# A decoder layer on eight cores: prologue steps regrouped, biases moved to ScalarE, weight passes of 1,024 columns

## The chip, the cores and the metric

The kernel runs on one Trainium2 chip, on 8 cores at once. Each core computes 128 of the 1,024 rows of the result and shares nothing with the others. Each core has a matrix engine (TensorE, PE in the views; PEld is its weight load), a vector engine (VectorE, DVE), an activation engine (ScalarE, ACT), a general engine (GpSimd, POOL) and a queue that issues transfers (SyncE, SP). The time of a run is the device time of the slowest core, in microseconds (us). The traced core is the slowest one of a profiled execution, here core 3.

## The reference, cut to what matters

```python
# 1. a selective state-space block, then residual and layer norm
proj = einsum('blh,eh->bel', x, Win);  hs, gate = proj[:, :512], proj[:, 512:]
hs = silu(causal_conv4(hs, Wconv) + bconv)
dt_in, Bm, Cm = split(einsum('bdl,pd->blp', hs, Wx))        # 128, 16, 16
dt = softplus(einsum('blr,dr->bld', dt_in, Wdt) + bdt)
dA = exp(-exp(A_log) * dt);  dBu = dt * Bm * hs
h_t = dA_t * h_(t-1) + dBu_t                                # 16 states for each of 512 channels
y = (sum_n h * Cm + hs * D) * silu(gate)
x = layernorm(x + y @ Wout.T)
# 2. a cross term with the context, then residual and layer norm
q, k = ctx @ Wq.T + bq, ctx @ Wk.T + bk
x = layernorm(x + einsum('bln,bmn->blm', x, softmax(q @ k.T)))
# 3. a feed-forward block with quantised weights and activations
weight_quant(w): s = 1 / clip(mean(abs(w)), 1e-5); w -> clip(round(w * s), -1, 1) / s
x = layernorm(x + bitlinear(silu(bitlinear(x, W1)), W2))
```

## The kernel before

A core holds 256 time steps (128 earlier ones for the state, 128 of its own). The 512 channels lie in four chunks of 128 partitions. The program has a prologue, a scan stage of 32 steps and a tail.

**Prologue.** PE projects the four chunks (`proj`, order 0, 3, 1, 2). For chunks 0 to 2 ACT applies the first tap of the convolution (`first_tap`) and DVE adds the three others (`earlier_taps`); POOL does chunk 3. ACT's `silu` gives `hs`. PE forms `xdt` (the input of `dt`) and `bc` (the rows of B and C); DVE copies them out. PE multiplies by `wdt` (`dt_proj`), in three parts: chunk 0, chunk 1, and chunks 2 and 3 together, and ACT takes the softplus of each part, with the copy of the transposed B and C rows (`read_bcT`) after the first. Those rows go to memory and come back broadcast over partitions, as `Cb` (C) and `Bb` (the last pair of B); both transfers are issued by SP. ACT then loads the table of the exponential.

**Scan stage.** A step handles two states of one chunk: 32 steps, eight for each chunk. For each step ACT writes `decay` (two exponentials, `decays`), PE writes the input terms into one of four banks (`input_terms`), DVE runs the recurrence over 512 columns (`scan_states`, result `h`), POOL multiplies by C (`apply_c`, result `hc`) and PE sums it into `y` (`sum_y`). In the last pair of each chunk (steps 7, 15, 23 and 31) POOL writes the input terms to `ub` instead of PE. `u` is `dt * hs` of a chunk (`dt_times_hs`); PE transposes it (`u_transpose`).

**The order of everything else** is set by hand. A loop over slots 0 to 35 runs in each engine's program; in slot s ACT computes the decays of step s, PE the input terms of step s and the sum of step s - 4, DVE the scan of step s - 1. The tables `PE_AT`, `ACT_AT`, `POOL_AT` and `DVE_AT` name the slot in which each other piece follows: the gate, the transposes of `u`, queries and keys (`qk`), the energy and its softmax (`nmax`, `ex`), the gated outputs `z`, and the quantisation of the weights. That has these pieces: the absolute sum of w1 on DVE (`abs_w1`, four passes) and of w2 on ACT (`abs_w2`, four passes of 512 columns), the sum over partitions on PE (`sum_weights`), the mean and its inverse on DVE (`weight_mean`, `winv`), and on ACT a scaling and a sign pass over each weight (`scale_weights`, `sign_weights`), each in four passes of 512 columns. Each engine works through its own program strictly in order and waits at semaphores. The eight banks of PE's output memory are used in turn by the names listed in `BANK_USES`; a name may be written when the one ahead of it was read.

**Tail.** After step 31 DVE makes the last product with C, PE sums it, and a single chain runs through two norms, the quantised feed-forward block and the store. ACT does the four sign passes of w2 there, behind a table load and ahead of the copy of `qT`.

## Time and profile before

| | |
|---|---|
| time, median of 3 runs | 82.88 us (82.79 to 83.21) |
| profiled execution | 82.95 us; span of its slowest core (3) 81.2 us |
| spans of cores 0 to 7 | 80.0, 80.2, 78.3, 81.2, 80.1, 79.3, 80.6, 79.8 us |
| granted clock of cores 0 to 7 | 0.991, 0.984, 0.986, 1.000, 0.985, 0.998, 0.996, 0.991 |
| busy on core 3, of 81.2 us | PE 70.2, PEld 55.6, DVE 61.7, ACT 59.2, POOL 45.0 |
| chain that ended last, by engine | ACT 33%, DMA 21%, PE 17%, DVE 15%, issue 5% |

The span is what the trace shows from the first to the last instruction of a core; 1.75 us of the profiled time lie around it. Four engines are busy for more than half of the span, and none is busy throughout, so the whole-span shares do not tell which one sets the time of a stage; that is read stage by stage. A row of a timeline gives the start, the time from the start of its first to the end of its last instruction, the engine, the line, output and input, the count, and in brackets the idle time ahead of it with what ended it. Successive instructions overlap a little: the distance from start to start is shorter than the duration.

### The profile page before, as it was taken

What the parts mean: (1) busy time and instruction counts of PE and PEld (TensorE: products, weight loads), DVE (VectorE), ACT (ScalarE), POOL (GpSimd) and SP (SyncE); (2) the same over time, 40 slices, a digit from 0 to 9 for tenths busy, and PEclk for the clock granted to TensorE, in tenths of its full rate; (3) what the DMA queues carried; (4) which work ended last, traced back from release to release, by engine and by line L of the source; (5) the groups of instructions that cost most, each with busy time, mean ns of one, the idle gap of its engine ahead of it and who ended that gap; (6) DMA issues with size and microseconds to landing.
All of it is one profiled execution on the core that took longest, in us unless ns stands there. A gap on an engine that the chain in (4) does not pass through costs nothing.

```text
span 81.2 us, 1231 instructions; the slowest of 8 cores (78.3 to 81.2 us)
## 1 busy us (share of the span) xinstructions
PE 70.2 (86%) x387; PEld 55.6 (69%) x387; DVE 61.7 (76%) x101; ACT 59.2 (73%) x128; POOL 45.0 (56%) x69
## 2 busy tenths in 40 slices
PE   4999499979998949999999999999999779698700
PEld 4977299858766828899898899988897454243400
DVE  1003584597899999999999999999999629649370
ACT  4247646579999909699999999999992089363630
POOL 3010896049958799646949589996698304000000
PEclk9999999999999999999999999999999999999999
DMA  1767999300999992000000000000000000000001
GB/s 5 237 179 143 297 304 326 145 9 0 88 290 274 379 384 85 0 4 0 0 0 4 8 0 0 0 0 0 0 0 0 0 8 0 0 0 0 0 0 65
DMA packets 3210, 6.56 MB, mean 81 GB/s; under 512 B 498, under 2 KB 1924, under 8 KB 2948
## 3 DMA queue, kind: packets, MB, share of 16 engines
q1 hardware_dynamic: 3060, 6.35, 27.0%
q10 hardware_dynamic: 144, 0.13, 0.5%
q8 instruction: 3, 0.05, 0.2%
q14 instruction: 3, 0.02, 0.1%
HBM read 6.34 MB, written 0.14 MB: 80 GB/s over the span
## 4 chain that ended last, share of the span: by engine, by line
ACT 33%; DMA 21%; PE 17%; DVE 15%; issue 5%; SPq 4%; POOL 2%; DVEq 0%; ACTq 0%
ACT decay L734 17%; DMA Bb<-b_rows 11%; DMA win<-in_win 8%; DVE h L1050 4%; ACT w2f L712 3%; ACT w1q L721 3%; SPq L279 3%; ACT w1f L712 2%; PE bank L351 2%; PE bank L463 2%; PE bank L361 2%; DMA c_rows<-bc_rows 2%; PE bank L483 2%; DVE hmax L1101 2%; POOL ub L883 2%
## 5 line engine op out<-in xcount | busy, mean ns | idle before, releaser
L1050 DVE TENSOR_TENSOR_SCAN h<-decay,bank 128x512 f32<-128x512 f32 x28 | 32.5, 1202 | 0.9 <-PE bank L463 0.7
L895 POOL TENSOR_TENSOR hc<-h,Cb 128x256 f32<-128x256 f32 x31 | 25.2, 826 | 7.8 <-DVE h L1050 6.6
L463 PE MATMUL bank<-diag_B,uT 128*128 128x256 f32 x112 | 28.6, 382 | 0.5 <-DVE uT L1016 0.5
L734 ACT ACTIVATE decay<-dt,negA 128x255 f32<-128x255 f32 x64 | 27.8, 501 | 0.0
L463 PEld LDWEIGHTS bank<-diag_B,uT 128*128 128x128 f32 x112 | 19.5, 190 | 2.5 <-DVE uT L1016 0.8
L483 PE MATMUL bank<-ident,hc 128*128 128x128 f32 x64 | 12.1, 277 | 1.7 <-POOL hc L895 1.5
L483 PEld LDWEIGHTS bank<-ident,hc 128*128 128x128 f32 x64 | 8.3, 141 | 4.8 <-POOL hc L895 2.3
L869 POOL TENSOR_TENSOR diag_B<-ident,bc 128x512 f32<-128x512 f32 x6 | 6.2, 1056 | 3.8 <-DVE diag_B L994 3.8
L492 PE MATMUL bank<-w1q,identb 128*128 128x512 bf16 x27 | 6.2, 379 | 0.0
L1050 DVE TENSOR_TENSOR_SCAN h<-decay,ub 128x512 f32<-128x512 f32 x4 | 5.9, 1482 | 0.0
L333 PE MATMUL bank<-xT,win 128*128 128x256 f32 x16 | 4.8, 450 | 1.2 <-DMA win<-in_win 1.1
L883 POOL TENSOR_TENSOR ub<-u,Bb 128x512 f32<-128x512 f32 x4 | 5.1, 1274 | 0.6 <-DMA Bb<-b_rows 0.6
L957 DVE SCALAR_TENSOR_TENSOR conv<-bank,vec,conv 128x255 f32<-128x255 f32 (+2 forms) x9 | 4.3, 481 | 1.3 <-ACT conv L641 0.9
L333 PEld LDWEIGHTS bank<-xT,win 128*128 128x128 f32 x16 | 3.3, 226 | 2.6 <-DMA win<-in_win 1.8
L320 PE MATMUL bank<-ones 128*128 128x128 f32 x16 | 3.8, 431 | 1.2 <-DVE ones L949 1.2
L492 PEld LDWEIGHTS bank<-w1q,identb 128*128 128x128 bf16 x27 | 2.6, 98 | 3.1
L320 PEld LDWEIGHTS bank<-ones 128*128 128x128 f32 x16 | 3.5, 330 | 1.2 <-DVE ones L949 1.2
L703 ACT ACTIVATE w2q<-w2f 128x512 bf16<-128x512 f32 x4 | 2.5, 620 | 1.9 <-DMA w2f<-in_w 1.9
L740 ACT ACTIVATE zT<-bank 128x128 f32<-128x128 f32 x4 | 1.1, 272 | 3.3 <-PE bank L512 3.3
L951 DVE TENSOR_SCALAR negA<-negA 128x64 f32<-128x64 f32 x1 | 0.2, 196 | 4.3 <-ACT negA L772 4.3
L911 POOL TENSOR_TENSOR std<-vareps,phalf 128x1 f32<-128x1 f32 x1 | 0.6, 568 | 4.5 <-DVE vareps L1082 4.5
L712 ACT ACTIVATE w2f<-w2f,winv 128x512 f32<-128x512 f32 x4 | 2.9, 729 | 0.0
(136 smaller groups left out, 110.7 us busy)
## 6 DMA issues: line engine op xcount, KB each, us to landing
w1f<-in_w SPq DMA_DIRECT2D x1, 1024.0 KB, 10.0
w2f<-in_w SPq DMA_DIRECT2D x1, 1024.0 KB, 11.1
Cb<-c_rows SPq DMA_DIRECT2D x1, 768.0 KB, 7.6
wing<-in_wing SPq DMA_DIRECT2D x1, 512.0 KB, 10.8
...
```

The source lines that it names most:

```text
L320: nc.tensor.matmul(bank("bc")[:, 0:P], ones[:, 0:P], ones[:, 0:P], start=True, stop=True)
L333: mm = nc.tensor.matmul(bank(name)[:, 0:T], win[:, c, k, :], xT[:, k, :], start=(k == 0), stop=(k == HK - 1))
L463: mm = nc.tensor.matmul(inputs(step).rearrange("p (j t) -> p j t", j=2)[:, :, half * M:(half + 1) * M], uT[:, c, half, :], diag_B[:, half, ...
L483: mm = nc.tensor.matmul(bank(f"y{c}")[:, 0:P], hc[:, step % HC_RING, j, :], ident[:, :], is_transpose=True, start=False, stop=(n + j == N ...
L492: nc.tensor.matmul(bank("q2T1"), identb[:, :], w1q[:, 0, 0:512], start=True, stop=True)
L712: nc.scalar.activation(w, w, ACT.Copy, scale=winv[:, which:which + 1], bias=ROUND).then_inc(wscaled_ready[which], 1)
L734: a = nc.scalar.activation(decay[:, step % DECAY_RING, j, 1:T], dt[:, c, 1:T], ACT.Exp, scale=negA[:, i:i + 1])
L869: nc.gpsimd.tensor_tensor(diag_B[:, :, n, :], ident[:, :].unsqueeze(1).unsqueeze(1).to_broadcast([P, 2, 2, P]), bc[:, :, n].unsqueeze(3).t ...
L883: nc.gpsimd.tensor_tensor(ub[:, turn % 2, :, :], u[:, c, :].unsqueeze(1).to_broadcast([P, 2, T]), Bb[:, POOL_PAIRS.index(n // 2), :, :], A ...
L895: nc.gpsimd.tensor_tensor(hc[:, step % HC_RING, :, :], h[:, step % H_RING, :, M:T], Cb[:, n:n + 2, :], ALU.mult).then_inc(hc_ready, 1)
L957: return nc.vector.scalar_tensor_tensor(out=conv[:, c, j:T], in0=bank(f"proj{c}")[:, 0:T - j], scalar=vec[:, V_CONV + c * K + K - 1 - j:V_ ...
L1050: nc.vector.tensor_tensor_scan(h[:, step % H_RING, :, :].rearrange("p j t -> p (j t)"), decay[:, step % DECAY_RING, :, :].rearrange("p j t ...
```

## The change

- Prologue: ACT's first tap of chunk 1 stands ahead of the first `silu`; DVE's cast of the identity moves behind the taps; the copy of B and C rows moves from ACT to DVE; `dt_proj` and the softplus work chunk by chunk, with `dt3` in the bank of `dt0`. `UT_PARTS` takes over the old parts for the transposes of `u`.
- ACT instead of DVE adds the biases of q and k (slot 12; the product itself moves from slot 8 to 9, the energy from 12 to 14).
- The absolute sum of w2 takes two passes of 1,024 columns on ACT, so PE's sum for w2 has two columns to add instead of four. Scaling and sign take two passes of 1,024 columns for each weight. The second scaling pass of w2 moves behind the scan stage.
- PE's sum for w1 moves from slot 11 to 4 and DVE's mean from slot 12 to 5; the scaling of w1 from slots 15 to 20 to slots 9 and 10. Steps of one chain that stood close (softmax sums, transposes of z, attention) stand one or two slots further apart.
- `u` of chunks 2 and 3 moves from slots 7 and 8 to 4 and 5, its transpose from 10 to 8. POOL's small step for w1 waits until the last scan is done.

On ACT, at the end of the prologue, these are the rows before: softplus of chunk 0, the copy of B and C rows, softplus of the others (`dt` is the result, bank6, bank4 and bank7 the projections), the table load and the first decays.

```order
L669 ACTIVATE dt<-bank6,vec 128x256
L681 COPY bc_rows<-bank1 32x256
L669 ACTIVATE dt<-bank4,vec 128x256
L669 ACTIVATE dt<-bank7,vec 128x256 x2
L787 ACT_TABLE_LOAD
L734 ACTIVATE decay<-dt,negA 128x255 x10
```

The same place of ACT after the change:

```order
L666 ACTIVATE dt<-bank6,vec 128x256
L666 ACTIVATE dt<-bank4,vec 128x256
L666 ACTIVATE dt<-bank7,vec 128x256
L666 ACTIVATE dt<-bank6,vec 128x256
L784 ACT_TABLE_LOAD
L733 ACTIVATE decay<-dt,negA 128x255 x10
```

The copy is gone from ACT, and chunk 2 no longer shares a bank, and so a wait, with chunk 3.

On DVE, from the last pass over w1 in slot 1 to the first mean, these are the rows before (`h` are scans, `g` the gate, `u`, `qk` and `wmean` as above):

```order
L1006 TENSOR_REDUCE wsum<-w1f 128x1
L1050 SCALAR_TENSOR_TENSOR h<-decay,bank 128x512 x5
L981 SCALAR_TENSOR_TENSOR g<-gth,bank 128x512
L1050 SCALAR_TENSOR_TENSOR h<-decay,bank 128x512
L1012 TENSOR_TENSOR u<-dt,hs 128x256
L1050 SCALAR_TENSOR_TENSOR h<-decay,ub 128x512
L1012 TENSOR_TENSOR u<-dt,hs 128x256
L1050 SCALAR_TENSOR_TENSOR h<-decay,bank 128x512
L999 TENSOR_SCALAR qk<-bank,vec 128x256
L1000 TENSOR_SCALAR qk<-bank,vec 128x256
L1050 SCALAR_TENSOR_TENSOR h<-decay,bank 128x512 x3
L1032 TENSOR_SCALAR wmean<-bank 128x1
```

The same stretch of DVE after the change:

```order
L1005 TENSOR_REDUCE wsum<-w1f 128x1
L1049 SCALAR_TENSOR_TENSOR h<-decay,bank 128x512 x3
L1011 TENSOR_TENSOR u<-dt,hs 128x256
L1049 SCALAR_TENSOR_TENSOR h<-decay,bank 128x512
L1031 TENSOR_SCALAR wmean<-bank 128x1
L1033 RECIPROCAL winv<-wmean 128x1
L1011 TENSOR_TENSOR u<-dt,hs 128x256
L1049 SCALAR_TENSOR_TENSOR h<-decay,bank 128x512
L982 SCALAR_TENSOR_TENSOR g<-gth,bank 128x512
L1049 SCALAR_TENSOR_TENSOR h<-decay,bank 128x512
L1049 SCALAR_TENSOR_TENSOR h<-decay,ub 128x512
L1049 SCALAR_TENSOR_TENSOR h<-decay,bank 128x512 x4
```

Both `u` and the mean now stand ahead of the scan that reads `ub`, and the two bias passes (`qk`) are gone from DVE.

On PE, slot 4, after the change: transpose of `u`, input terms (`diag_B,uT`), the skip term (`diag_D,hs`), the first sum over C products (`ident,hc`), then the four columns of w1's sum (`wsum,mean_of`), then the next input terms:

```order
L409 MATMUL bank<-ident,u 128x128 x2
L462 MATMUL bank<-diag_B,uT 128x2x128 x2
L472 MATMUL bank<-diag_D,hs 128x128
L482 MATMUL bank<-ident,hc 128x128 x2
L443 MATMUL bank<-wsum,mean_of 128x1 x4
L462 MATMUL bank<-diag_B,uT 128x2x128 x2
```

Before, w1's sum stood in slot 11 of PE, behind the second transpose of `u`:

```order
L411 MATMUL bank<-ident,u 128x128 x4
L463 MATMUL bank<-diag_B,uT 128x2x128 x2
L483 MATMUL bank<-ident,hc 128x128 x2
L444 MATMUL bank<-wsum,mean_of 128x1 x4
L463 MATMUL bank<-diag_B,uT 128x2x128 x2
L473 MATMUL bank<-diag_D,hs 128x128
L483 MATMUL bank<-ident,hc 128x128 x2
L387 MATMUL bank<-qk 128x256 x2
```

The four columns moved seven slots up; the energy (`qk`), here in slot 12, moved two slots down.

```diff
@@ tables
-DT_PARTS = [(0, 1), (1, 2), (2, 4)]
+UT_PARTS = [(0, 1), (1, 2), (2, 4)]
...
-ACT_AT = {"gate": 5, "uT": {4: 1, 11: 2}, "zT": {19: 0, 26: 1, 29: 2}, "ex": 17, "attT": 24,
+ACT_AT = {"uT": {4: 1, 12: 2}, "gate": 5, "qk": 12, "ex": 18, "zT": {21: 0, 27: 1, 29: 2}, "attT": 25,
...
-PIECES = 4
+ABS_PIECES = (4, 2)
+PIECES = 2
@@ PE
+            def dt_proj(c):
+                name = f"dt{c}"
+                if c == 0:
                     pe.wait_ge(ld["wdt"], 16)
                     wait_read(pe, "xdt")
+                wait_free(pe, name)
+                nc.tensor.matmul(bank(name)[:, 0:T], wdt[:, c * P:(c + 1) * P], dtin[:, :], start=True, stop=True,
+                                 skip_group_check=True).then_inc(full(name), 1)
...
-                name, lo, hi = f"wsum{i + 1}", i * PIECES, (i + 1) * PIECES
-                pe.wait_ge(wabs_ready[i], PIECES)
+                name, lo = f"wsum{i + 1}", i * ABS_PIECES[0]
+                hi = lo + ABS_PIECES[i]
+                pe.wait_ge(wabs_ready[i], ABS_PIECES[i])
@@ ACT
+            def softplus(c):
+                wait_full(act, f"dt{c}")
+                nc.scalar.activation(dt[:, c, :], bank(f"dt{c}")[:, 0:T], ACT.Softplus,
+                                     bias=vec[:, V_BDT + c:V_BDT + c + 1]).then_inc(read(f"dt{c}"), 1)
...
+            def read_qk():
+                wait_full(act, "qk")
+                nc.scalar.activation(qk[:, 0, :], bank("qk")[:, 0:H], ACT.Identity, bias=vec[:, V_BQ:V_BQ + 1])
+                nc.scalar.activation(qk[:, 1, :], bank("qk")[:, H:2 * H], ACT.Identity,
+                                     bias=vec[:, V_BK:V_BK + 1]).then_inc(read("qk"), 1)
...
             first_tap(0)
             read_proj3()
+            first_tap(1)
             silu(0)
-            first_tap(1)
...
             nc.scalar.preload_act_table_set("silu_and_others")
+            scale_weights(1, 1)
             for i in range(PIECES):
                 sign_weights(1, i)
@@ POOL
             def step_of_w1():
+                pool.wait_ge(h_ready, STEPS)
                 pool.wait_ge(winv_ready, 1)
@@ DVE
+            def read_bcT():
+                wait_full(dve, "bcT")
+                nc.vector.tensor_copy(bc_rows[:, :], bank("bcT")[0:BC_ROWS, 0:T]).then_inc(read("bcT"), 1)
...
-            def read_qk():
...
             constants()
-            dve.wait_ge(ld["ident"], 16)
-            nc.vector.tensor_copy(identb[:, :], ident[:, :])
             earlier_taps(0)
             earlier_taps(1)
             earlier_taps(2)
+            dve.wait_ge(ld["ident"], 16)
+            nc.vector.tensor_copy(identb[:, :], ident[:, :])
             read_xdt()
             read_bc()
             first_B_diagonals(0)
+            read_bcT()
             dt_times_hs(0)
```

## Rows read from the trace of the kernel before

**Rows 1.** Busy time of each engine in 50 to 60 us, core 3

```profile
50.00:60.00 10.00, 10.00 (x65) 8.86 (x64) 9.87 (x10) 10.00 (x24) 8.56 (x10) 1.00 0.00 0
```

**Rows 2.** Timeline of ACT, end of the prologue, core 3

```profile
15.84 0.47 ACT L669 ACTIVATE dt<-bank,vec 128x256 f32<-128x256 f32 x1 [0.97 <-PE bank L398]
...
17.35 0.84 ACT L669 ACTIVATE dt<-bank,vec 128x256 f32<-128x256 f32 x2 [0.39 <-PE bank L398]
18.21 1.28 ACT L787 ACT_TABLE_LOAD   x1
```

**Rows 3.** Timeline of PE, end of the prologue, core 3

```profile
15.86 1.46 PE L398 MATMUL bank<-dtin,wdt 128*128 128x256 f32 x6
...
18.05 1.13 PE L463 MATMUL bank<-diag_B,uT 128*128 128x256 f32 x4 [0.52 <-DVE uT L1016]
```

**Rows 4.** Timeline of DVE, first part of the scan stage, core 3

```profile
20.50 1.22 DVE L1050 TENSOR_TENSOR_SCAN h<-decay,bank 128x512 f32<-128x512 f32 x1 [0.72 <-PE bank L463]
21.64 0.66 DVE L1006 TENSOR_REDUCE wsum<-w1f 128x1 f32<-128x512 f32 x1
...
29.49 0.82 DVE L1012 TENSOR_TENSOR u<-dt,hs 128x256 f32<-128x256 f32 x1
30.24 1.74 DVE L1050 TENSOR_TENSOR_SCAN h<-decay,ub 128x512 f32<-128x512 f32 x1
31.91 0.89 DVE L1012 TENSOR_TENSOR u<-dt,hs 128x256 f32<-128x256 f32 x1
32.72 1.21 DVE L1050 TENSOR_TENSOR_SCAN h<-decay,bank 128x512 f32<-128x512 f32 x1
33.84 0.45 DVE L999 TENSOR_SCALAR qk<-bank,vec 128x256 f32<-128x256 f32 x1
...
34.61 2.32 DVE L1050 TENSOR_TENSOR_SCAN h<-decay,bank 128x512 f32<-128x512 f32 x2
```

**Rows 5.** Timeline of DVE, later scans, core 3

```profile
42.48 1.20 DVE L1050 TENSOR_TENSOR_SCAN h<-decay,ub 128x512 f32<-128x512 f32 x1
...
56.88 4.79 DVE L1050 TENSOR_TENSOR_SCAN h<-decay,bank 128x512 f32<-128x512 f32 x4
...
61.90 1.65 DVE L1050 TENSOR_TENSOR_SCAN h<-decay,ub 128x512 f32<-128x512 f32 x1
```

**Rows 6.** Timeline of ACT, scan stage and tail, core 3

```profile
30.49 0.63 ACT L703 ACTIVATE w2q<-w2f 128x512 bf16<-128x512 f32 x1 [1.91 <-DMA w2f<-in_w]
...
58.34 0.91 ACT L734 ACTIVATE decay<-dt,negA 128x255 f32<-128x255 f32 x2
...
66.84 2.56 ACT L721 ACTIVATE w2q<-w2f,nround 128x512 bf16<-128x512 f32 x4
70.30 0.37 ACT L744 COPY qT<-bank 128x256 bf16<-128x256 bf16 x1 [0.90 <-PE bank L539]
```

**Rows 7.** Timeline of PE, scan stage, core 3

```profile
30.09 0.44 PE L483 MATMUL bank<-ident,hc 128*128 128x128 f32 x2 [1.22 <-POOL hc L895]
...
34.92 0.95 PE L444 MATMUL bank<-wsum,mean_of 128*128 128x1 f32 x8
35.73 1.11 PE L463 MATMUL bank<-diag_B,uT 128*128 128x256 f32 x4
...
58.74 1.03 PE L463 MATMUL bank<-diag_B,uT 128*128 128x256 f32 x4
```

**Rows 8.** Timeline of POOL, start and end of the scan stage, core 3

```profile
24.27 1.42 POOL L895 TENSOR_TENSOR hc<-h,Cb 128x256 f32<-128x256 f32 x2 [0.87 <-DMA Cb<-c_rows]
...
62.56 0.98 POOL L907 TENSOR_SCALAR wback<-wmean 128x1 f32<-128x1 f32 x1
```

**Rows 9.** Timeline of PE, last projection of the prologue, core 3

```profile
9.83 0.92 PE L333 MATMUL bank<-xT,win 128*128 128x256 f32 x3 [1.12 <-DMA win<-in_win]
```

**Rows 10.** Timeline of DVE, taps of chunk 1, core 0

```profile
9.75 1.52 DVE L957 SCALAR_TENSOR_TENSOR conv<-bank,vec,conv 128x255 f32<-128x255 f32 x3 [0.94 <-ACT conv L641]
```

**Rows 11.** Timeline of DVE, `u` of chunk 2, core 2

```profile
27.93 0.40 DVE L1012 TENSOR_TENSOR u<-dt,hs 128x256 f32<-128x256 f32 x1
```

More of the change, by code:

```diff
@@ L66 @@
     ["bc", "y0", "y2", "acc0"],
-    ["dt0", "gate", "energy", "vT", "acc1"],
-    ["dt2", "uT1", "qk", "wsum1", "wsum2", "zT0", "attT", "zT1", "zT2", "wg", "zT3", "qT", "down"],
+    ["dt0", "dt3", "gate", "energy", "vT", "acc1"],
+    ["dt2", "uT1", "wsum1", "qk", "wsum2", "zT0", "attT", "zT1", "zT2", "wg", "zT3", "qT", "down"],
 ]
@@ L171, in decoder_layer @@
         zT = sb("zT", [P, DC, M])
-        wsum = sb("wsum", [P, 2 * PIECES])
+        wsum = sb("wsum", [P, sum(ABS_PIECES)])
         wmean = sb("wmean", [P, 2])
@@ L389, in energy @@
                 mm.then_inc(full("energy"), 1)
-            def dt_proj(part):
-                lo, hi = DT_PARTS[part]
-                name = f"dt{part}"
-                if part == 0:
+            def dt_proj(c):
+                name = f"dt{c}"
+                if c == 0:
                     pe.wait_ge(ld["wdt"], 16)
                     wait_read(pe, "xdt")
-                for c in range(lo, hi):
-                    mm = nc.tensor.matmul(bank(name)[:, (c - lo) * T:(c - lo + 1) * T], wdt[:, c * P:(c + 1) * P],
-                                          dtin[:, :], start=True, stop=True, skip_group_check=True)
-                mm.then_inc(full(name), 1)
+                wait_free(pe, name)
+                nc.tensor.matmul(bank(name)[:, 0:T], wdt[:, c * P:(c + 1) * P], dtin[:, :], start=True, stop=True,
+                                 skip_group_check=True).then_inc(full(name), 1)
             def u_transpose(part):
-                lo, hi = DT_PARTS[part]
+                lo, hi = UT_PARTS[part]
                 name = f"uT{part}"
@@ L581, in _ @@
             bc_transpose()
-            dt_proj(1)
-            dt_proj(2)
+            for c in range(1, DC):
+                dt_proj(c)
             u_transpose(0)
@@ L663, in gate_tanh @@
                 nc.scalar.activation(gth[:, :], bank("gate"), ACT.Tanh, scale=0.5).then_inc(gtanh_ready, 1)
-            def softplus(part):
-                lo, hi = DT_PARTS[part]
-                wait_full(act, f"dt{part}")
-                for c in range(lo, hi):
-                    a = nc.scalar.activation(dt[:, c, :], bank(f"dt{part}")[:, (c - lo) * T:(c - lo + 1) * T], ACT.Softplus,
-                                             bias=vec[:, V_BDT + c:V_BDT + c + 1])
-                a.then_inc(read(f"dt{part}"), 1)
+            def softplus(c):
+                wait_full(act, f"dt{c}")
+                nc.scalar.activation(dt[:, c, :], bank(f"dt{c}")[:, 0:T], ACT.Softplus,
+                                     bias=vec[:, V_BDT + c:V_BDT + c + 1]).then_inc(read(f"dt{c}"), 1)
             def read_uT(part):
-                lo, hi = DT_PARTS[part]
+                lo, hi = UT_PARTS[part]
                 wait_full(act, f"uT{part}")
@@ L677, in read_uT @@
                                bank(f"uT{part}")[:, 0:(hi - lo) * T]).then_inc(read(f"uT{part}"), 1)
-            def read_bcT():
-                wait_full(act, "bcT")
-                nc.scalar.copy(bc_rows[:, :], bank("bcT")[0:BC_ROWS, 0:T]).then_inc(read("bcT"), 1)
             def exp_energy():
@@ L782, in _ @@
             nc.scalar.preload_act_table_set("softplus")
-            softplus(0)
-            read_bcT()
-            softplus(1)
-            softplus(2)
+            for c in range(DC):
+                softplus(c)
             nc.scalar.preload_act_table_set("exp_and_others")
@@ L1149, in _ @@
             read_uT0()
-            for i in range(PIECES - 1):
+            for i in range(ABS_PIECES[0] - 1):
                 abs_w1(i)
```

38 lines of the change are left out of this document (17 added, 21 removed).

## The prediction

> **What bounds the kernel now.** I read the spans of the cores first: core 3 is the slowest (81.2 us, the others 78.3 to 80.6), so its trace is the one that sets the 82.95 us of the profiled execution; 1.75 us lie around the span. Busy time by stage came next. In 50 to 60 us PE and ACT are busy for 10.00 of 10 us and DVE for 9.87 [rows 1]: three engines are full at once, so no edit on one of them alone can be worth its whole length. The timelines of the three then say who waits for whom.
>
> The scan stage lasts on DVE from 20.50 us [rows 4] to about 63.55 (61.90 + 1.65) [rows 5]. DVE works almost without a gap in it, so whatever leaves DVE there counts, until another engine is late. ACT is that engine at the end: the decays of step 29 run from 58.34 for 0.91, to 59.25 [rows 6], and the four scans that begin at 56.88 take 4.79 where three distances of 1.12 and a last scan of 1.2 make 4.56 [rows 5]; some 0.2 us is DVE waiting for ACT. PE is not far: the input terms of step 30 are under way at 58.74 and end at 59.77 [rows 7], and scan 30 starts at 60.48 (56.88 + 4.79 less its own 1.19). The slack of PE is 0.71 us.
>
> How the stage begins matters too. The view puts DVE's wait at 20.50 down to PE [rows 4]. But PE wrote the first terms from 18.05 on, four records of 1.13 [rows 3], ready before 19.2; ACT's table load began at 18.21 and took 1.28 [rows 2], and two decays of 0.91 behind it end at 20.4. ACT releases scan 0. The prologue itself hangs in core 3 on a late projection weight, for which PE waits 1.12 us until 9.83 [rows 9].
>
> **The change part by part.** All against the profiled 82.95.
>
> *Taps and cast.* On core 3 the last chunk's projection follows at 9.83 + 1.1, its first tap on ACT and its other taps on DVE after that, whatever stood earlier. ACT's first tap of chunk 1 and the cast of the identity therefore move inside waits: 0. On a core whose weights came in time DVE waits 0.94 us for that tap [rows 10]; there part of it, up to some 0.5, goes. Those cores end earlier already, so it does not move the time; the price of the edit on core 3 is 0 while the late transfer covers it.
>
> *Softplus by chunk.* PE makes the last three projections in six records from 15.86 to 17.32 [rows 3], about 0.45 for a chunk after the first. ACT now takes chunk 2 when its own is done, at 16.9, instead of with chunk 3 at 17.35. Two passes took 0.84 [rows 2]; one of them, 0.37, leaves the chain ahead of the table load: -0.37 (between 0, if PE's bank wait delays chunk 3, and -0.47, one whole pass). The wait for `dt0`'s bank hides: its reader, the softplus from 15.84 for 0.47, ends at 16.31, before PE gets to chunk 3. DVE's copy of the B and C rows fits where ACT's was, so SP issues the broadcasts when it did; no DMA is moved past another. Late next is still ACT's load, now ending at about 19.1; scan 0 starts at 20.13.
>
> *Biases off DVE.* Two passes, from 33.84 to the next scan at 34.61 [rows 4]: -0.77 on DVE. ACT pays 0.84 for two passes of this size [rows 2].
>
> *u of chunks 2 and 3.* They took 0.82 and 0.89 while POOL ran products beside them [rows 4]; on core 2 one took 0.40 [rows 11]. At slot 4, about 25.2, POOL is in its second product (24.27 + 1.42 makes 25.69) [rows 8], so the first is contended again and the second partly. Bounds 0.40 to 0.89 each, hence -0.91 to +0.07 together; I take 0.6 each: -0.51.
>
> *Scan 7*, which reads `ub`, took 1.74 behind a `u`; scan 15, behind another scan, 1.20 [rows 4, 5]. Now scan 7 follows a scan: between -0.54 and 0. POOL has a backlog there (below), so I take -0.34. Scan 15 now follows the energy's maximum: 0 to +0.54; I take +0.2. The row says that a scan of two buffers is long when it does not follow a scan directly. The Trainium skill, page "SBUF — State Buffer", section "SBUF: two separate sides", has a rule for it: a VectorE instruction with two SBUF inputs and a GpSimd instruction that reads SBUF take one port pair exclusively, and the later one is blocked for all of the other. By that rule a scan right behind a scan gets ahead of POOL's product, and any step in between lets POOL in first, which speaks against the new place of the maximum. With the rule the sum has the +0.2; without it, the time would be that much earlier.
>
> *w1's sum and mean.* The mean costs DVE the same in slot 5 as in slot 12. On PE eight records leave a full stretch: 34.92 to 35.73, -0.81 [rows 7]. They go to slot 4, ahead of a place where PE waits 1.22 us until 30.09 for POOL [rows 7], which hides them. w2's sum has half of the columns: -0.40. DVE reaches the mean at about 27.0 (20.13, five scans of 1.13 or so, the pass over w1 of 0.6, a `u` of 0.6); PE, after its first sum over a product of POOL from 24.27 on, ends w1's sum at about 26.2. Hidden by 0.8.
>
> *1,024 columns.* A 512-column pass costs 0.64 (2.56 for four) and a 255-column one about 0.45 (0.91 for two) [rows 6]. From that slope I take 1.06 for 1,024, with bounds 0.64 and 1.28. In the loop ACT loses 16 passes of 512 and gets seven of 1,024 and the biases: 10.2 less 7.4 and 0.84, some 2 us off. It also idled 1.91 us for w2's transfer [rows 6], which the later first pass covers with decays and w1's scaling. ACT leaves the critical path: the 0.2 us at scan 29 goes, and nothing else, since DVE did not wait otherwise. In the tail, three passes of 1.06 follow the load from 66.84: 70.0, against the copy at 70.30 [rows 6]; hidden by 0.28. At 1.28 each the copy would be 0.4 late: 0 to +0.4, I take 0.
>
> *POOL's wait.* The step of 0.98 at 62.56 [rows 8] moves behind the last scan, beside DVE's last product. DVE needs no waking by another engine there; 0, at worst +0.98 by its own row. Its result is used 6 us later.
>
> *The sum.* DVE's path: -0.37 - 0.77 - 0.51 - 0.34 + 0.20 - 0.20 = -1.99. PE's path: from 30.09 on it runs without a gap, less 0.81 and 0.40, and its slack of 0.71 may be used up: -1.92 at most. The smaller one counts: -1.9 us. Profiled 82.95 becomes 81.05; the profile stood 0.07 above the median, so the median goes from 82.88 to 81.0.
>
> **The rivals.**
>
> *PE takes the place of ACT and DVE at once.* Records of PE have modelled ends, so some of the 0.71 may be the real distance from PE to a scan. If half of it is, the gain is 1.21 + 0.35, and if PE also loses what it now does in the slack of its queue, 1.2 to 1.4: 81.6. For it: PE is as full as ACT [rows 1]. Against it: the terms of step 12 end at 36.84 [rows 7], and scan 12 cannot start before 37.9, behind scans 9 and 10 (34.61 to 36.93) [rows 4] and 11, so DVE does not follow PE closely there.
>
> *The port.* Both `u` at 0.89, scan 7 at 1.74 and scan 15 the same: DVE gains 0.37 + 0.77 + 0.20 - 0.07 - 0.54, which is 0.73: 82.15. For it: every such row on core 3 beside a busy POOL is long [rows 4]. Against it: scan 15 and `u` on core 2 were short [rows 5, 11].
>
> *The late core is another.* Where no core's weights come late, all start the stage earlier, by 0.3 to 0.5 more: 80.5. Against it: three runs within 0.4 us of each other speak for a late transfer on some core each time.
>
> *Slower: the mean waits for C's broadcast.* A new chain: `Cb` lands, POOL's first product, PE's first sum, w1's sum, DVE's mean in slot 5, and every scan behind it, ACT's scaling too. It bites if `Cb` lands more than 0.8 us later than in [rows 8]; beyond that each microsecond costs one. At 2.7 the gain is gone; at 3.5 the time is 83.7. Against it: here it has the 0.8, and the transfer's issue is not moved.
>
> **How the numbers follow.** Forecast 0.60, PE 0.17, the port 0.09, another late core 0.10, C's broadcast 0.04. What a measurement tells from no change is 0.5%, 0.41 us. The first, second and fourth are faster, and half of the third, whose bounds reach close to no change: 0.91; 0.05 within; 0.04 slower. The likeliest alone would give 80.6 to 81.5. The range takes in 80.5 on one side (with some spread between executions: 80.3) and the port on the other, where DVE's bounds end at 82.2: 80.3 to 82.2.
>
> **What would show it.** Scan 0 on the slowest core 0.3 to 0.5 us earlier against the end of `dt0`; no wait of scans for ACT, whose last decays end some 4 us ahead of scan 31; PE's wait for POOL near 30 us still there, shorter by w1's sum at most; `u` at slots 4 and 5, scan 7 and scan 15 as priced; last scan ending 1.9 earlier; from there to the store the same time. A DVE gap ahead of the mean in slot 5, a gap ahead of `qT`'s copy, or PE ending its terms right ahead of every scan from step 13 on would make the prediction wrong.

## The result

The changed kernel takes 80.77 us (median of 4 runs, 80.52 to 80.96) against 83.04 us (82.79 to 85.0) for the kernel before on the same chip: a ratio of 0.973, 95% interval 0.969 to 0.978. The ratio leaves out the 85.0, an execution in a slower state of the chip, 2.7% above the fastest. The profiled execution took 80.74 us, so 2.21 less than the 82.95 profiled before; the forecast was 1.9 less. The total is nearly the forecast one, but it came from other places, and that is what the experiments are about.

Head of the page after, with the line of its part 1 on busy time and the shares of the chain that ended last:

```profile
span 79.0 us, 1213 instructions; the slowest of 8 cores (77.4 to 79.0 us)
...
PE 69.2 (88%) x383; PEld 55.6 (70%) x383; DVE 60.4 (76%) x100; ACT 57.9 (73%) x117; POOL 43.4 (55%) x69
...
PE 49%; DVE 17%; DMA 14%; POOL 7%; ACT 4%; issue 3%; SPq 1%; DVEq 0%; ACTq 0%
```

The slowest core is now core 6. ACT has 4% of the chain, PE 49%. The stretch of [rows 1], here for the kernel after (the columns are the same):

```profile
50.00:60.00 10.00, 10.00 (x63) 8.86 (x62) 10.00 (x11) 6.00 (x17) 8.65 (x11) 1.00 0.00 0
```

Of the three full engines two are left: ACT is down from 10.00 to 6.00 us, PE and DVE are full. The granted clock of TensorE in this stretch is 1.00, its upper level, as before.

The timeline of ACT on core 6, prologue and tail, answers to [rows 2, 6]:

```profile
15.05 0.47 ACT L666 ACTIVATE dt<-bank,vec 128x256 f32<-128x256 f32 x1 [0.94 <-PE bank L397]
15.70 1.34 ACT L666 ACTIVATE dt<-bank,vec 128x256 f32<-128x256 f32 x3 [0.18 <-PE bank L397]
17.05 1.28 ACT L784 ACT_TABLE_LOAD   x1
...
27.69 1.14 ACT L711 ACTIVATE w1f<-w1f,winv 128x1024 f32<-128x1024 f32 x1
28.73 0.90 ACT L733 ACTIVATE decay<-dt,negA 128x255 f32<-128x255 f32 x2
...
56.19 0.28 ACT L739 ACTIVATE zT<-bank 128x128 f32<-128x128 f32 x1 [2.16 <-PE bank L511]
56.36 1.69 ACT L733 ACTIVATE decay<-dt,negA 128x255 f32<-128x255 f32 x4
...
68.11 0.37 ACT L743 COPY qT<-bank 128x256 bf16<-128x256 bf16 x1 [0.23 <-PE bank L538]
```

From the first `dt` to the table load it is 2.00 us (15.05 to 17.05), where it was 2.37 (15.84 to 18.21). The first `dt` itself is 0.79 earlier. A pass of 1,024 columns lasts 1.14 and lets the next instruction start after 1.04. In the tail ACT still waits 0.23 for `qT`'s bank: the longer passes are covered.

DVE on core 6 through the scan stage, to be laid beside [rows 4, 5]:

```profile
19.34 1.22 DVE L1049 TENSOR_TENSOR_SCAN h<-decay,bank 128x512 f32<-128x512 f32 x1 [0.36 <-PE bank L462]
...
24.41 0.40 DVE L1011 TENSOR_TENSOR u<-dt,hs 128x256 f32<-128x256 f32 x1
24.72 1.21 DVE L1049 TENSOR_TENSOR_SCAN h<-decay,bank 128x512 f32<-128x512 f32 x1
25.85 0.13 DVE L1031 TENSOR_SCALAR wmean<-bank 128x1 f32<-128x1 f32 x1
...
26.22 0.62 DVE L1011 TENSOR_TENSOR u<-dt,hs 128x256 f32<-128x256 f32 x1
...
29.60 1.27 DVE L1049 TENSOR_TENSOR_SCAN h<-decay,ub 128x512 f32<-128x512 f32 x1
...
33.65 2.33 DVE L1049 TENSOR_TENSOR_SCAN h<-decay,bank 128x512 f32<-128x512 f32 x2 [0.56 <-PE bank L462]
...
40.01 1.39 DVE L1049 TENSOR_TENSOR_SCAN h<-decay,ub 128x512 f32<-128x512 f32 x1
...
46.40 3.43 DVE L1049 TENSOR_TENSOR_SCAN h<-decay,bank 128x512 f32<-128x512 f32 x3
49.75 1.75 DVE L1049 TENSOR_TENSOR_SCAN h<-decay,ub 128x512 f32<-128x512 f32 x1
...
54.94 4.54 DVE L1049 TENSOR_TENSOR_SCAN h<-decay,bank 128x512 f32<-128x512 f32 x4
...
59.71 1.66 DVE L1049 TENSOR_TENSOR_SCAN h<-decay,ub 128x512 f32<-128x512 f32 x1
```

Four scans at the end take 4.54 where they took 4.79: DVE no longer waits for ACT. Scan 7 (29.60) is short, scan 15 (40.01) a little long, as priced. Scan 23 (49.75) takes 1.75, which nothing in the prediction spoke of. At 33.65 DVE waits 0.56 for PE, on this core alone of the eight.

**Where the time went, by stage and by core.** For every core I cut the timelines at the starts of four instructions: the first `dt` on ACT, scan 0 on DVE, the last `hc` on DVE, and the last `y_out`. One profiled execution each, means over the eight cores, in us; worked out from the timelines:

| kernel | first `dt` | to scan 0 | scan stage | tail |
|---|---|---|---|---|
| before | 15.24 | 4.66 | 42.48 | 15.02 |
| after | 14.72 | 4.30 | 41.77 | 15.02 |
| before's slowest, core 3 | 15.84 | 4.66 | 43.08 | 15.02 |
| after's slowest, core 6 | 15.05 | 4.29 | 42.06 | 15.01 |

From slowest to slowest the first `dt` gives 0.79, the way to scan 0 gives 0.37, the stage 1.02, the tail 0.01. The forecast had 0, 0.37, 1.55 and 0. So the stage brought half a microsecond less than said (0.71 on the mean of the cores, less than half of the 1.55), and the start, costed at nothing, made up for it. The start is luck in good part: of the 0.79, the last projection on PE ended 1.50 earlier on core 6 (9.46) than on core 3 before (10.96), where a weight came late, and the way from there to the first `dt` was 0.71 longer. On the mean of the cores the three gains are 0.52, 0.36 and 0.71, in sum 1.6 of the 2.21; the rest is that the slowest core stands less far from the others (81.2 against a mean span of 79.9 before, 79.0 against 78.4 after).

The same cut at the four scans that read `ub`, means over the cores (the first segment begins with scan 0, the last ends with the last `hc`; in brackets the duration of the scan that ends the segment):

| kernel | to scan 7 | to scan 15 | to scan 23 | to scan 31 | to `hc` |
|---|---|---|---|---|---|
| before | 9.60 (1.75) | 11.93 (1.20) | 9.54 (1.33) | 9.72 (1.65) | 1.69 |
| after | 10.54 (1.28) | 9.85 (1.38) | 9.73 (1.75) | 9.97 (1.65) | 1.69 |

The gain lies between scans 7 and 15 (2.08, of which 0.94 only moved ahead of scan 7); the second half of the stage loses 0.43.

### The profile page after: what moved, and what is told of

The parts are those of the page before. It is cut to its first block, busy times and chain, and to the rows that moved or that the text cites. A ratio compares the mean times of both kernels' runs of the same rounds, so it can differ in the third digit from the quotient of the medians.

```text
span 79.0 us, 1213 instructions; the slowest of 8 cores (77.4 to 79.0 us)
## 1 busy us (share of the span) xinstructions
PE 69.2 (88%) x383; PEld 55.6 (70%) x383; DVE 60.4 (76%) x100; ACT 57.9 (73%) x117; POOL 43.4 (55%) x69
## 4 chain that ended last, share of the span: by engine, by line
PE 49%; DVE 17%; DMA 14%; POOL 7%; ACT 4%; issue 3%; SPq 1%; DVEq 0%; ACTq 0%
PE bank L462 20%; DMA Bb<-b_rows 12%; PE bank L482 7%; PE bank L320 5%; DVE h L1049 4%; PE bank L333 4%; POOL conv L852 3%; DMA c_rows<-bc_rows 2%; POOL tap L847 2%; DVE hmax L1100 2%; POOL ub L883 2%; PE bank L351 1%; PE bank L563 1%; PE bank L520 1%; PE bank L421 1%
## 5 line engine op out<-in xcount | busy, mean ns | idle before, releaser
L895 POOL TENSOR_TENSOR hc<-h,Cb 128x256 f32<-128x256 f32 x31 | 23.9, 790 | 6.9 <-DVE h L1049 5.0
L733 ACT ACTIVATE decay<-dt,negA 128x255 f32<-128x255 f32 x64 | 27.2, 502 | 0.0
L333 PEld LDWEIGHTS bank<-xT,win 128*128 128x128 f32 x16 | 3.8, 246 | 0.7
L847 POOL TENSOR_SCALAR tap<-raw,vec 128x255 f32<-128x255 f32 (+2 forms) x3 | 1.4, 487 | 3.1 <-ACT raw L654 3.1
L649 ACT ACTIVATE hs<-conv 128x256 f32<-128x256 f32 x4 | 1.5, 409 | 1.6 <-POOL conv L852 0.9
```

The lines of the kernel that those rows point to most:

```text
L333: mm = nc.tensor.matmul(bank(name)[:, 0:T], win[:, c, k, :], xT[:, k, :], start=(k == 0), stop=(k == HK - 1))
L733: a = nc.scalar.activation(decay[:, step % DECAY_RING, j, 1:T], dt[:, c, 1:T], ACT.Exp, scale=negA[:, i:i + 1])
L847: a = nc.gpsimd.tensor_scalar(tap3[:, j - 1, j:T], raw3[:, 0:T - j], vec[:, i:i + 1], 1.0, ALU.mult, ALU.mult)
L895: nc.gpsimd.tensor_tensor(hc[:, step % HC_RING, :, :], h[:, step % H_RING, :, M:T], Cb[:, n:n + 2, :], ALU.mult).then_inc(hc_ready, 1)
```

## The experiments

Theory A is the prediction's: DVE's path sets the length of the stage, and its terms add. The rivals are told in each text; P stands for PE as the engine that bounds. A ratio is to the kernel before, with its interval; the changed kernel has 0.973 (0.969 to 0.978). Each kernel has one traced execution. Since the first `dt` differs from one execution to another of the same prologue (means of 14.72 to 15.33 over eleven kernels below), a term of the stage is read from the stage's own length in the trace.

**x1: the prologue's part alone, on the kernel before.** Softplus by chunk, the copy of the B and C rows on DVE, tap and cast moved; nothing else.

```diff
+            for c in range(DC):
+                softplus(c)
-            softplus(0)
-            read_bcT()
-            softplus(1)
-            softplus(2)
...
```

> The kernel before with the prologue part alone (taps, cast, copy of the B and C rows, softplus by chunk). Theory A (the stage is bound by DVE and just behind it by ACT, the prologue adds in front): dt of chunk 0 0.3 to 0.5 us earlier as a mean over the cores, softplus to scan 0 4.66 to 4.30, the scan stage unchanged at about 42.5 or up to 0.3 longer, since the transfers of B and w2 hold POOL and ACT; time -0.5 to -0.8 us, ratio 0.990 to 0.994. Rival C (the earlier start in the changed kernel was the luck of early weights): only the 0.36 of the softplus, and that is lost again at the wait for w2's transfer; ratio 0.997 to 1.000.

Ratio 0.999 (0.995 to 1.003), as the rival has it. The way to scan 0 is 4.30 instead of 4.66, just as in the changed kernel, yet the stage lasts 43.06 instead of 42.48, 0.33 of it between scans 23 and 31, where [rows 1] shows ACT full. In the kernel before, an earlier scan 0 buys no time. That the stage gives all of it back rests on two traced executions and is not shown: over all executions behind the ratio the mean span of the eight cores falls from 80.4 to 80.0, while that of the slowest stays (81.5 and 81.4).

**x2: the biases of q and k alone, on the kernel before.**

```diff
-"g2": 6, "qk": 9, "w1_mean": 12
+"g2": 6, "w1_mean": 12
-ACT_AT = {"gate": 5, "uT"
+ACT_AT = {"gate": 5, "qk": 9, "uT"
...
```

> The kernel before with the biases of q and k on ACT (slot 9) alone. Theory A: DVE loses 0.77, but ACT, already just behind DVE at step 29, gains 0.84 of work less the 0.6 it idles for the transpose of u, so the scans of the last chunk wait for decays: between 0.3 faster and 0.3 slower, ratio 0.996 to 1.004, and DVE shows waits for decays from step 25 on. Rival B (DVE alone bounds): 0.77 faster, ratio 0.991.

Slower: 1.010 (1.005 to 1.014), more than theory A allowed, and the stage is 42.97. Two of the scans on its slowest core, core 1:

```profile
48.59 1.22 DVE L1052 TENSOR_TENSOR_SCAN h<-decay,bank 128x512 f32<-128x512 f32 x1
50.00 1.22 DVE L1052 TENSOR_TENSOR_SCAN h<-decay,bank 128x512 f32<-128x512 f32 x1 [0.19 <-ACT decay L740]
```

They stand 1.41 apart instead of some 1.12. The 0.43 saved between scans 7 and 15 (11.50) is lost behind it twice over (to scan 23 and 31: 10.04 and 10.32). The biases are a gain only once ACT has been relieved.

**x3: the changed kernel with the passes over the weights cut to 512 columns, in their old slots**, with all of w2's scaling inside the loop again.

```diff
-          "w2_abs": {11: 0, 13: 1}, "scale": ({9: 0, 10: 1}, {22: 0}), "sign": {15: 0, 19: 1}}
+          "w2_abs": {9: 0, 10: 1, 12: 2, 13: 3}, "scale": ({15: 0, 16: 1, 18: 2, 20: 3}, {24: 0, 25: 1, 27: 2, 28: 3}),
+          "sign": {17: 0, 19: 1, 21: 2, 22: 3}}
-ABS_PIECES = (4, 2)
-PIECES = 2
+ABS_PIECES = (4, 4)
+PIECES = 4
...
```

> The changed kernel with the weight passes of ACT in pieces of 512 columns and in the slots of the kernel before, all of w2's scaling inside the loop; the rest as changed. Theory A: ACT has some 2 us more in the loop and waits for w2's transfer again, its decays end as late as before or later, DVE waits for them in the last chunk: 0.6 to 1.6 us slower than the changed kernel (81.4 to 82.4). Rival B (ACT did not matter): as the changed kernel, 80.8.

Ratio 1.012 (1.007 to 1.017): the whole gain of the change is gone and more. The stage is 43.99, so 2.2 longer than after; I had expected less. ACT and DVE on the slowest core, core 3 (ACT first):

```profile
46.59 0.91 ACT L734 ACTIVATE decay<-dt,negA 128x255 f32<-128x255 f32 x2
47.38 0.73 ACT L712 ACTIVATE w1f<-w1f,winv 128x512 f32<-128x512 f32 x1
48.00 0.91 ACT L734 ACTIVATE decay<-dt,negA 128x255 f32<-128x255 f32 x2
```

```profile
50.57 1.22 DVE L1049 TENSOR_TENSOR_SCAN h<-decay,bank 128x512 f32<-128x512 f32 x1 [0.35 <-ACT decay L734]
...
59.22 1.22 DVE L1049 TENSOR_TENSOR_SCAN h<-decay,bank 128x512 f32<-128x512 f32 x1 [0.59 <-PE bank L463]
```

A step of ACT is two decays and one pass: 46.59 to 48.00 is 1.41, against 1.12 of DVE for a scan. The scans follow ACT, and further on PE is late as well (0.59). The wide passes in their new places are therefore what makes the change possible, not a saving of their own: they take ACT out of the chain, and DVE's terms begin to count. How much of that is the width and how much the places, the run does not part.

**x4: the changed kernel with the biases back on DVE**, in its slot 10.

```diff
-ACT_AT = {"uT": {4: 1, 12: 2}, "gate": 5, "qk": 12,
+ACT_AT = {"uT": {4: 1, 12: 2}, "gate": 5,
-"g2": 6, "z"
+"g2": 6, "qk": 10, "z"
...
```

> The changed kernel with the biases of q and k back on DVE (slot 10). Theory A (DVE bounds its stage): 0.6 to 0.8 us slower than the changed kernel (81.4 to 81.6), the stage 0.7 longer on cores where PE does not wait for B's transfer. Rival P (PE bounds): 0.0 to 0.3 slower, since DVE's waits for PE absorb the two passes.

Ratio 0.982 (0.975 to 0.988). The stage is 42.37, 0.60 longer, with 0.65 more between scans 7 and 15. The cores differ there by the length of scan 7 and by PE's wait on core 6; where neither adds to it, the stretch is 9.67 after and 10.45 or 10.46 here, 0.78 longer. That is the 0.77 of the rows, and no core waits for PE or ACT in its scans behind the first. Theory A.

**x5: the changed kernel with w1's sum in slot 11, its mean in slot 12, its scaling later.**

```diff
-"wsum1": 4, "qk": 9,
+"qk": 9, "wsum1": 11,
-"w1_mean": 5,
+"w1_mean": 12,
-"scale": ({9: 0, 10: 1}, {22: 0}), "sign": {15: 0, 19: 1}
+"scale": ({15: 0, 16: 1}, {22: 0}), "sign": {18: 0, 20: 1}
...
```

> The changed kernel with w1's sum on PE back in slot 11, its mean on DVE in slot 12 and the scaling and sign passes of w1 after it. Theory A (DVE bounds the stage on most cores, PE only where B's transfer is late): the mean costs DVE the same in either place, so 0.0 to 0.3 us slower than the changed kernel (80.8 to 81.1), with waits of DVE for PE between steps 9 and 16. Rival P (PE bounds, and the 0.81 us hidden in its wait near 30 us was the gain): 0.7 to 0.9 slower (81.5 to 81.7).

Ratio 0.987 (0.982 to 0.993), stage 42.24, 0.47 longer: more than theory A has for a mean that costs DVE the same in either slot. Behind scan 0 no scan waits for PE, except on one core. What does is the step behind the mean, here on core 1:

```profile
35.75 0.17 DVE L1033 RECIPROCAL winv<-wmean 128x1 f32<-128x1 f32 x1
36.27 0.29 DVE L1057 TENSOR_TENSOR z<-bank,g 128x128 f32<-128x128 f32 x1 [0.35 <-DVE winv L1033]
```

A gap of 0.35 or 0.36 stands there on all eight cores, and neither before nor after has it: it is 0.36 of the 0.47. The trace puts it to the reciprocal, which had ended at 35.92. PE was not late with `z`'s bank: its last sum into it ended at 33.32, and in the kernel before the same pieces stand in the same slots on PE and DVE without a gap. What the gap is stays open, and so does the rest of the time, which by the two ratios is some 1.1 us longer and not 0.47.

**x6: the changed kernel with the old prologue.**

```diff
-            earlier_taps(0)
-            earlier_taps(1)
-            earlier_taps(2)
             dve.wait_ge(ld["ident"], 16)
             nc.vector.tensor_copy(identb[:, :], ident[:, :])
+            earlier_taps(0)
+            earlier_taps(1)
+            earlier_taps(2)
```

(with softplus, tap and copy as before too)

> The changed kernel with the prologue of the kernel before (taps, cast, copy, softplus in three parts). Theory A (with ACT relieved the earlier start is kept): softplus to scan 0 back at 4.66, 0.36 longer, dt of chunk 0 later by 0.1 to 0.4 as a mean, the stage the same or up to 0.2 shorter: 0.4 to 0.8 us slower than the changed kernel (81.2 to 81.6). Rival C (the prologue is worth nothing here either, as alone on the kernel before): the stage takes the difference back, 80.8.

Ratio 0.979 (0.974 to 0.983), 0.5% above the changed kernel's; the two intervals overlap. The way to scan 0 is 4.66 again; the first `dt` is at 15.71. On its slowest core, core 2, DVE shows what the cast's place can cost:

```profile
8.34 0.38 DVE L1145 CAST identb<-ident 128x128 bf16<-128x128 f32 x1 [2.82 <-DMA ident<-in_ident]
8.64 1.50 DVE L969 SCALAR_TENSOR_TENSOR conv<-bank,vec,conv 128x255 f32<-128x255 f32 x3
...
11.07 2.94 DVE L969 SCALAR_TENSOR_TENSOR conv<-bank,vec,conv 128x255 f32<-128x255 f32 x6 [0.94 <-ACT conv L642]
```

The taps stood behind a cast that waited for a late identity, and behind ACT's tap as well. Over the three kernels with the old prologue (before, x2, x6) the first `dt` has a mean of 15.47 and a slowest core of 16.24 on average; over the eleven with the new one (after and the rest of the runs here) 15.06 and 15.72. That mixes the edits with the luck of the transfers. From the end of the last projection on PE to the first `dt`, means over the cores, it is 5.52 to 5.61 with the old prologue and 5.18 to 5.31 with the new one. So the edits that I costed at nothing are worth 0.28 between before (5.53) and after (5.25), and the rest of the earlier start is when the weights came. On 16 cores, of both prologues, that way is 4.88 to 4.92, the shortest there is, and on each of them PE had waited for a weight ahead of the last projection: there the late transfer covers the edits, as the prediction said.

**x7: the changed kernel with w2's transfer issued after the first part of C has landed.**

```diff
+            sp.wait_ge(C_loaded, 16)
             load("w2", w2f[:, :], w2_d)
```

> The changed kernel with the transfer of w2 issued after the first part of C has landed. If w2's megabyte shares the transfer engines with B's rows, B lands 1 to 3 us earlier, PE's wait of up to 1.4 us for POOL near 30 us goes, and the slowest core gains up to 0.5 us; w2 must still land before ACT's slot 11 at 31.4. If B's time is its own, nothing changes for it and w2 is late: 0 to 1 us slower.

Ratio 0.973 (0.967 to 0.980): no change in time. The stage shrinks by 0.39 to 41.38, and its spread over the cores from 0.83 (41.26 to 42.09) to 0.44 (41.12 to 41.56); no scan but the first waits for PE. In the kernel after, core 6's `Bb` lands late, and POOL and then PE wait for it; that is the place of [rows 7, 8] (POOL first, then PE):

```profile
27.83 1.27 POOL L883 TENSOR_TENSOR ub<-u,Bb 128x512 f32<-128x512 f32 x1 [1.27 <-DMA Bb<-b_rows]
```

```profile
29.85 0.44 PE L482 MATMUL bank<-ident,hc 128*128 128x128 f32 x2 [1.40 <-POOL hc L895]
```

In x7 the longest such wait of POOL is 0.39, and DVE's wait of 0.56 for PE is on no core. That this is the edit's doing is not shown: x10 and x11 below have the same edit, and on one core of each POOL waits 1.11 and 1.18 for `Bb` and DVE 0.56 for PE. What all three share is that POOL's second wait for `Cb` is 0.49 at most, where each other kernel has one of 0.9 to 1.8 on some core (after: 1.21). The 0.39 of the stage did not show in the time, whose interval is as wide.

**x8: the changed kernel with the softmax's sums one slot earlier**, on ACT, POOL and DVE.

```diff
-"ex": 18,
+"ex": 17,
-POOL_AT = {"ssum": 19}
+POOL_AT = {"ssum": 18}
-"ssum": 18, "vT"
+"ssum": 17, "vT"
```

> The changed kernel with the exponential, the inverse sums and POOL's diagonals each one slot earlier, as before the change. If POOL's queue in front of scan 23 is what made that scan 1.75 us long instead of 1.34 (the diagonals now stand right ahead of the last chunk's input terms), it is 1.2 to 1.4 again and the stage 0.4 us shorter: 80.3 to 80.5. Rival (scan 23 is long because DVE arrives at another moment of POOL's row of products): 1.75 stays, 80.8.

Ratio 0.969 (0.961 to 0.977), stage 41.42, 0.35 shorter. Scan 23 lasts 1.32 to 1.34 on all eight cores instead of 1.75 or 1.76. DVE and POOL, core 4 (DVE first); then POOL of the kernel after, core 6:

```profile
45.98 3.43 DVE L1049 TENSOR_TENSOR_SCAN h<-decay,bank 128x512 f32<-128x512 f32 x3
49.33 1.34 DVE L1049 TENSOR_TENSOR_SCAN h<-decay,ub 128x512 f32<-128x512 f32 x1
```

```profile
45.55 0.72 POOL L901 TENSOR_SCALAR diag_srec<-ident,srec 128x128 f32<-128x128 f32 x2
...
46.93 1.28 POOL L883 TENSOR_TENSOR ub<-u,Bb 128x512 f32<-128x512 f32 x1
48.16 4.43 POOL L895 TENSOR_TENSOR hc<-h,Cb 128x256 f32<-128x256 f32 x5
```

```profile
47.08 0.72 POOL L901 TENSOR_SCALAR diag_srec<-ident,srec 128x128 f32<-128x128 f32 x2
...
49.00 4.42 POOL L895 TENSOR_TENSOR hc<-h,Cb 128x256 f32<-128x256 f32 x5
```

In both kernels scan 23 follows scan 22 directly. What differs is POOL: after the change `diag_srec`, in slot 19, stands right ahead of `ub`, and POOL's row of products begins 0.75 ahead of the scan (49.00 to 49.75) instead of 1.17 (48.16 to 49.33). So the neighbour on DVE, by which I had read the long scans, is not what decides; the place of the scan in POOL's row of products does: the product under way at the scan's start has 0.67 to go in the kernel after and 0.25 in x8, and that is the 0.42. The Trainium skill, page "SBUF — State Buffer", section "SBUF: two separate sides", says that whichever of a VectorE instruction with two SBUF inputs and a GpSimd instruction that reads SBUF starts first holds the shared port pair to its end. The lengths agree with it: both scans end 1.08 us behind the end of that product.

**x9: the changed kernel with DVE's copy of `vT` behind the last `hc`**, and PE's value sums placed accordingly.

```diff
                     last_apply_c()
+                    read_vT()
...
+            acc_vG(0)
             z_transpose(DC - 1)
-            acc_last_z()
+            acc_vG(1)
+            acc_last_z(1)
+            acc_v()
+            acc_last_z(0)
```

> The changed kernel with DVE's copy of vT moved from ahead of scan 31 to behind the last product of C, and PE's value sums moved behind the last output sums. Scan 31 then follows scan 30 directly. Theory A (DVE bounds the end of the stage, and a scan of ub is long only when a step stands between it and a scan): scan 31 lasts 1.20 instead of 1.65 us, and its start is 0.3 us earlier, so the last product of C ends 0.7 to 0.75 earlier; PE's value sums are still in time for the tail, whose length from the last hc to the store stays within 0.2 of 15.0 us: time 0.5 to 0.75 us shorter than the changed kernel. Rival (the value sums were in the shadow of the stage's end, and now stand in the chain of the tail): the tail grows by 0.3 to 0.8 us and the time stays.

The rival: ratio 0.981 (0.977 to 0.985). Scan 31 is 1.24 and the last segments are 0.31 and 0.42 shorter, as theory A has it, but the tail grows from 15.02 to 15.85. PE, core 4, and then the last `hc` and the two statistics on DVE:

```profile
62.55 0.67 PE L499 MATMUL bank<-G,vT 128*128 128x256 f32 x2
...
64.29 0.61 PE L506 MATMUL bank<-ident,vT 128*128 128x128 f32 x4
64.74 0.60 PE L532 MATMUL bank<-wout,zT 128*128 128x256 f32 x2
```

```profile
61.30 0.77 DVE L1072 TENSOR_TENSOR hc<-h,Cb 128x256 f32<-128x256 f32 x1
...
64.49 0.43 DVE L1077 BATCH_NORM_STATS2 stats<-bank 128x6 f32<-128x256 f32 x1 [1.60 <-PE bank L532]
65.37 0.43 DVE L1079 BATCH_NORM_STATS2 stats<-bank 128x6 f32<-128x256 f32 x1 [0.45 <-PE bank L532]
```

The value sums used to run beside scan 31; now they stand in the tail's chain, and the second statistic waits for them. That is 0.50 of the 0.84, counted from the end of the last `hc`. The other 0.34 is that `hc` itself, 0.76 or 0.77 on every core instead of 0.42: coming earlier, it starts while POOL is still in its last product. So the 0.73 is more than given back.

**x10: the edits of x7, x8 and x9 together.**

```diff
+            sp.wait_ge(C_loaded, 16)
-"ex": 18,
+"ex": 17,
-POOL_AT = {"ssum": 19}
+POOL_AT = {"ssum": 18}
+                    read_vT()
...
```

> The changed kernel with three edits together: the softmax sums one slot earlier (scan 23 1.33 instead of 1.75 us), w2's transfer behind the first part of C's rows, and vT's copy behind the last scan. Theory A (DVE's path adds up): 0.35 + 0.4 + 0.7 off the scan stage, 1.2 to 1.5 us; scan stage 40.3 to 40.7 on the mean of the cores, time 79.3 to 79.7 us. Rival (PE, which has little slack left, takes over): PE ends its terms right ahead of the scans after step 16, and of the 1.45 no more than 0.8 comes: 80.0 to 80.3 us.

Ratio 0.968 (0.965 to 0.972). The stage is 40.55, within what theory A gave, so 1.22 came off and PE did not take over; but the tail of 15.86 eats 0.84, and the time forecast there (79.3 to 79.7) is missed. Its interval meets that of the changed kernel: I count it as no proven gain. x7 with x8 and without x9 was not run.

**x11: x10 with the energy's maximum behind scan 15.**

```diff
-"energy": 15,
+"energy": 16,
```

(on DVE alone)

> As the one before, and the energy's maximum on DVE one slot later, behind scan 15 instead of ahead of it. Theory A: scan 15 lasts 1.20 instead of 1.39 us, and 0.15 to 0.2 us more goes from the stage. Rival: scan 16 or POOL's product takes the blocked time instead, and the stage stays as in the kernel with three edits.

Ratio 0.975 (0.970 to 0.979). DVE on core 0:

```profile
39.19 1.20 DVE L1052 TENSOR_TENSOR_SCAN h<-decay,ub 128x512 f32<-128x512 f32 x1
...
56.82 2.33 DVE L1052 TENSOR_TENSOR_SCAN h<-decay,bank 128x512 f32<-128x512 f32 x2 [0.19 <-PE bank L463]
```

Scan 15 lasts 1.19 or 1.20 on all cores, and scan 23 begins 0.21 earlier than in x10 (29.75 against 29.97 behind scan 0); by the last `hc` only 0.07 is left (40.48 against 40.55). Three cores wait for PE in scans behind the first, for 0.19 to 0.75 us in sum. That fits P, with a stage 1.3 us below the changed kernel's; that PE took all of what was lost is not shown, and the time is no shorter than that of x10.

**x12: the changed kernel with `u` of chunks 2 and 3 back in slots 7 and 8.**

```diff
-"u": {4: 2, 5: 3}
+"u": {7: 2, 8: 3}
-"uT": {3: 1, 8: 2}
+"uT": {3: 1, 10: 2}
```

(the second on PE)

> The changed kernel with u of chunks 2 and 3 back in slots 7 and 8 on DVE, and PE's last transpose of uT back in slot 10. Theory A (as in the prediction: u is cheaper early, and scan 7 short behind a scan): scan 7 lasts 1.74 again, two u cost what they cost in the kernel before (0.39 to 0.95 each), the stage grows by 0.5 to 0.9 us. Rival (u meets a product of POOL in either place, and early it also delays POOL, so that only scan 7's 0.35 to 0.55 is the gain of the move): the stage grows by 0.3 to 0.5 us at most, u keeps its mean of 0.64 us, and scan 7 begins earlier than 9.9 us behind scan 0.

Ratio 0.986 (0.982 to 0.990), stage 42.25, 0.48 longer. DVE on core 0:

```profile
28.94 0.82 DVE L1011 TENSOR_TENSOR u<-dt,hs 128x256 f32<-128x256 f32 x1
29.68 1.75 DVE L1049 TENSOR_TENSOR_SCAN h<-decay,ub 128x512 f32<-128x512 f32 x1
31.35 0.39 DVE L1011 TENSOR_TENSOR u<-dt,hs 128x256 f32<-128x256 f32 x1
```

Scan 7 is 1.74 to 1.76 on every core, 0.47 more than the mean after. The two `u` together have a mean of 0.96 over the cores, against 1.30 in slots 4 and 5 and 1.26 in the kernel before: the early place makes them dearer, not cheaper. A third thing changes that neither text has: on all eight cores scan 5 now waits 0.23 to 0.67 for PE, 0.45 on the mean, where no core waited after. Core 0, PE with w1's sum and the terms behind it, then the scan on DVE:

```profile
24.07 0.95 PE L443 MATMUL bank<-wsum,mean_of 128*128 128x1 f32 x8
24.89 1.11 PE L462 MATMUL bank<-diag_B,uT 128*128 128x256 f32 x4
```

```profile
26.09 1.22 DVE L1049 TENSOR_TENSOR_SCAN h<-decay,bank 128x512 f32<-128x512 f32 x1 [0.52 <-PE bank L462]
```

With a `u` in slots 4 and 5 DVE is busy while PE makes that sum. Scan 7 (+0.47), `u` (-0.34), scan 5 (+0.45) and core 6's wait for PE, which is gone (-0.07 on the mean), make 0.51 of the 0.48. Neither text hit all of it: the 0.48 is in the rival's bounds and just short of theory A's, but scan 7 does not begin ahead of 9.9 on five of the cores, and `u` did not keep its mean. What the move brings is the short scan and cover for w1's sum, less the dearer `u`. The time, some 1.0 us longer by the two ratios, rises by more than the stage; the rest is not explained.

## Why the prediction was right in its number and wrong in its terms

The time lay 0.23 below the forecast and inside the range. Two errors of opposite sign stand behind that, 0.79 at the start and 0.53 in the stage, and that they nearly cancel is luck.

*Right.* Softplus by chunk: -0.37 said, -0.36 measured in every kernel with it. Scan 15: +0.20 said, 1.20 to 1.38 measured, and x11 took it away again. The biases: -0.77 said, 0.78 by x4. w1's sum hidden by 0.8: PE's eight records run from 24.14 for 0.95 (core 6), and DVE begins the mean at 25.85 right behind a scan; that is 0.76, and no gap. The wide passes: 1.06 taken, 1.14 measured, 1.04 from start to start. The tail: unchanged, with ACT's 0.23 of cover left of the 0.28. ACT leaves the chain: yes, though its last decays end 1.7 us ahead of scan 31 (58.05 to 59.71) and not 4, because they wait behind `zT` (2.16).

*The first step that failed: taps and cast at 0 on the slowest core.* I had read one execution, in which a projection's weight came late on core 3 [rows 9], and took that cover for granted. Behind a late weight the 0 can hold (x6); but the slowest core need not be such a one. Core 6 after was not, x6 shows another late transfer, the identity's, in front of the taps, and the mean of the cores gives the edits 0.28. The 0.79 of the profiled pair is more than that by the luck of an execution in which no last projection ended later than 9.84, where core 3 before had 10.96. The rival of another late core, at 0.10, was right in this part, though not in its time, since it left the stage's gain whole.

*The second: `u`, -0.51.* Its sum is 1.30 after and 1.26 before: nothing. The rows of core 3 were two of the longest, and POOL is as busy in slots 4 and 5. x12 shows it cheaper in the late place, 0.96; what the early place has for it is that DVE does not wait for PE behind w1's sum.

*The third, a term that was missing: scan 23, +0.42.* The change moves `diag_srec` by one slot, to right ahead of `ub`. I listed neither of them; x8 undoes it and finds 0.35 in the stage.

*Scan 7*, -0.34 said, -0.47 measured: mis-sized within its bounds.

*The smaller of two paths.* The forecast took PE's cap of 1.92, with 1.99 on DVE. DVE's terms as measured (the biases 0.78, scan 7 0.47, ACT's waits 0.17, by which the stretch from scan 23 to 31 grew less than scan 23 itself, less 0.18 for scan 15, 0.42 for scan 23, 0.04 for `u` and 0.07 for PE's wait on core 6) give 0.71 for the stage, which is what was measured. PE's cap was never reached in the changed kernel except on core 6, where `Bb` came late; in x11, 1.3 us lower, three cores come up against it. The step that the mean in slot 5 had a price of nothing holds there, with the two `u` beside it (x12); x5's slot 12 is dearer by a gap that the trace does not explain.

*The rivals.* PE in ACT's and DVE's place: on one core of eight. The port: half of it came true (`u` and scan 15, and scan 23 on top). For the stage alone its sum gives 0.36 (0.73 less softplus), the forecast 1.55, and 0.71 was measured: it was the nearer of the two. C's broadcast: DVE's mean has no gap on any core.
